# Sending expert rows back to their tokens by scatter, in a mixture-of-experts stage with capacity

### What does this kernel compute?

```python
def _L0_ffn_ref(inputs, gate_weight, ln_gamma, ln_beta, wi, wo, ...):
    ...
    tokens = inputs.reshape(-1, H)
    residual = tokens
    tokens = _layer_norm(tokens, ln_gamma, ln_beta)
    ...
    logits = tokens.astype(jnp.float32) @ gate_weight.astype(jnp.float32).T
    probs = jax.nn.softmax(logits, axis=-1)
    top1 = jnp.argmax(logits, axis=-1)
    onehot = jax.nn.one_hot(top1, E, dtype=jnp.int32)
    rank_e = jnp.cumsum(onehot, axis=0) - onehot
    rank = jnp.sum(rank_e * onehot, axis=-1)
    keep = rank < CAPACITY
    weight = jnp.take_along_axis(probs, top1[:, None], axis=-1)[:, 0]
    weight = (weight * keep).astype(tokens.dtype)
    slot = jnp.where(keep, rank, 0)
    dispatch = jnp.zeros((E, CAPACITY, H), tokens.dtype)
    dispatch = dispatch.at[top1, slot].add(tokens * keep[:, None])
    h = jax.nn.gelu(jnp.einsum('ech,ehi->eci', dispatch, wi), approximate=False)
    expert_out = jnp.einsum('eci,eih->ech', h, wo)
    combined = weight[:, None] * expert_out[top1, slot]
    out = (residual + combined).reshape(inputs.shape)
    return out
...
x = x + _L0_ffn_ref(_layernorm(x, axis=-1), ...)
```

### What was edited?

A row of tokens becomes 129 numbers long: 128 features and the token's number. Rows go to `slots_in` and come back with that number; slots that no token fills carry numbers from 2048 on, stored with the zeros. Behind each expert, GpSimd scatters its two tiles of rows to `tokens_out` in DRAM at the numbers that came back. `tokens_out` has its first 2048 rows set to zero ahead of the stage. When all 16 scatters have landed, SyncE loads the 2048 rows in order with four plain DMAs, and VectorE updates x in four groups, each behind its load. The store to `slots_out`, the gather numbers and the gathers are gone.

```diff
--- before.py
+++ after.py
@@ -694,7 +694,8 @@
     TRASH = X8 * CAP
     with ExitStack() as ctx:
         m = Memory(nc, ctx, "cm")
-        TK, DS, DT = m.sb("tokens", [128, T, D]), m.sb("dispatched", [128, T, D]), m.sb("dispatchedT", [128, T * 128])
+        TKI, DSI, DT = m.sb("tokens", [128, T, D + 1]), m.sb("dispatched", [128, T, D + 1]), m.sb("dispatchedT", [128, T * 128])
+        TK, DS = TKI[:, :, 0:D], DSI[:, :, 0:D]
         wi, wo = m.sb("wi", [128, X8, I]), m.sb("wo", [128, X8, J, D])
         H = [m.sb(f"hidden{k}", [128, J, CAP]) for k in range(2)]
         gw, ln = m.sb("gateT", [128, X8]), m.sb("ln", [128, 2])
@@ -702,40 +703,38 @@
         before, rev, offs = m.sb("before", [128, 128]), m.sb("rev", [128, X8]), m.sb("offs", [128, X8])
         lg, w1, w2, oh = (m.sb(n, [128, T, X8]) for n in ("logits", "work1", "work2", "onehot"))
         col = m.sb("col", [128, 8, T])
-        idx, gidx = m.sb("idx", [128, T], i32), m.sb("gather_idx", [128, T], i32)
-        zrow, trash = m.sb("zrow", [128, D]), m.sb("trash_row", [128, T])
+        idx, home = m.sb("idx", [128, T], i32), m.sb("home_idx", [128, T], i32)
+        trash = m.sb("trash_row", [128, T])
         norm = NormTiles(m)
-        slots_dram = nc.dram_tensor("slots_in", (TRASH + 128 * T, D), fp32, kind="Internal").ap()
-        eout_dram = nc.dram_tensor("slots_out", (TRASH + 128, D), fp32, kind="Internal").ap()
+        slots_dram = nc.dram_tensor("slots_in", (TRASH + 128 * T, D + 1), fp32, kind="Internal").ap()
+        home_dram = nc.dram_tensor("tokens_out", (128 * T + TRASH, D), fp32, kind="Internal").ap()
         s, own = NormSems(m), m.sem("dve_own")
         loaded, w_loaded, const, zero, zeroed, logit, expd, chose, ranked, routed = (m.sem(n) for n in (
             "loaded", "w_loaded", "const", "zero", "zeroed", "logits", "exp", "chosen", "ranks", "routed"))
-        sent, back, turned, dt_out, up, act_out, down, eo, eo_out, got, added, trashed, dve_up = (m.sem(n) for n in (
-            "sent", "back", "turned", "dispT", "up", "hidden", "down", "expert_rows", "stored", "gathered", "added", "trashed", "dve_up"))
+        sent, back, turned, dt_out, up, act_out, down, eo, returned, homed, added = (m.sem(n) for n in (
+            "sent", "back", "turned", "dispT", "up", "hidden", "down", "expert_rows", "returned", "homed", "added"))
+        got = [m.sem(f"got{n}") for n in range(4)]
         def fetch(sp):
             sp.dma_start(gw[:, :], p["gateT0"]).then_inc(loaded, 16)
             sp.dma_start(ln[:, :], p["ln_cols"]).then_inc(loaded, 16)
             sp.wait_ge(zero, 2)
-            sp.dma_start(slots_dram[0:TRASH, :].rearrange("(t p) d -> p t d", p=128), TK[:, :, :]).then_inc(zeroed, 16)
-            sp.dma_start(eout_dram[TRASH:TRASH + 128, :], zrow[:, :]).then_inc(zeroed, 16)
+            sp.dma_start(slots_dram[0:TRASH, :].rearrange("(t p) d -> p t d", p=128), TKI[:, :, :]).then_inc(zeroed, 16)
+            sp.dma_start(home_dram[0:128 * T, :].rearrange("(t p) d -> p t d", p=128), TK[:, :, :]).then_inc(zeroed, 16)
             sp.dma_start(wi[:, :, :], p["wi"].rearrange("e h i -> h e i")).then_inc(w_loaded, 16)
             sp.dma_start(wo[:, :, :, :], p["wo"].rearrange("e (j i) h -> i e j h", i=128)).then_inc(w_loaded, 16)
 
         nc.gpsimd.memset(TK[:, :, :], 0.0).then_inc(zero, 1)
-        nc.gpsimd.memset(zrow[:, :], 0.0).then_inc(zero, 1)
+        nc.gpsimd.iota(TKI[:, :, D], pattern=[[128, T]], base=128 * T, channel_multiplier=1, allow_small_or_imprecise_dtypes=True).then_inc(zero, 1)
         norm_block(nc, c, "n2", fetch)
         bank = [m.ps(f"bank{q}") for q in range(8)]
         with nc.Block() as block:
             @block.sync
             def _(sp):
                 sp.wait_ge(sent, 16 * T)
-                sp.dma_start(DS[:, :, :], slots_dram[0:TRASH, :].rearrange("(t p) d -> p t d", p=128)).then_inc(back, 16)
-                for e in range(X8):
-                    sp.wait_ge(eo, e + 1)
-                    rows = eout_dram[CAP * e:CAP * e + CAP, :].rearrange("(t p) d -> p t d", p=128)
-                    sp.dma_start(rows, DS[:, SL * e:SL * e + SL, :]).then_inc(eo_out, 16)
-                sp.wait_ge(eo_out, 16 * X8)
-                sp.wait_ge(zeroed, 32)
+                sp.dma_start(DSI[:, :, :], slots_dram[0:TRASH, :].rearrange("(t p) d -> p t d", p=128)).then_inc(back, 16)
+                sp.wait_ge(returned, 16 * T)
+                for n in range(4):
+                    sp.dma_start(TK[:, 4 * n:4 * n + 4, :], home_dram[512 * n:512 * n + 512, :].rearrange("(t p) d -> p t d", p=128)).then_inc(got[n], 16)
 
             @block.gpsimd
             def _(pool):
@@ -746,18 +745,22 @@
                 nc.gpsimd.affine_select(out=before[:, :], in_=c.ones[:, :], compare_op=ALU.is_gt, fill=0.0,
                                         base=0, pattern=[[1, 128]], channel_multiplier=-1).then_inc(const, 1)
                 norm_pool(nc, pool, c.half, norm, s)
+                pool.wait_ge(zeroed, 32)
+                nc.gpsimd.iota(TKI[:, :, D], pattern=[[128, T]], base=0, channel_multiplier=1, allow_small_or_imprecise_dtypes=True).then_inc(const, 1)
+                pool.wait_ge(const, 3)
                 pool.wait_ge(routed, 1)
-                pool.wait_ge(zeroed, 32)
                 pool.wait_ge(s.normed_act, 4)
                 for t in range(T):
                     nc.gpsimd.indirect_dma_start(out=slots_dram, out_offset=bass.IndirectOffsetOnAxis(ap=idx[:, t:t + 1], axis=0),
-                                                 in_=TK[:, t, :], in_offset=None).then_inc(sent, 16)
-                pool.wait_ge(eo_out, 16 * X8)
+                                                 in_=TKI[:, t, :], in_offset=None).then_inc(sent, 16)
                 pool.wait_ge(sent, 16 * T)
-                for t in range(T):
-                    nc.gpsimd.indirect_dma_start(out=TK[:, t, :], out_offset=None, in_=eout_dram,
-                                                 in_offset=bass.IndirectOffsetOnAxis(ap=gidx[:, t:t + 1], axis=0)).then_inc(got, 16)
-                pool.wait_ge(got, 16 * T)
+                pool.wait_ge(homed, 1)
+                for e in range(X8):
+                    pool.wait_ge(eo, e + 1)
+                    for k in range(SL * e, SL * e + SL):
+                        nc.gpsimd.indirect_dma_start(out=home_dram, out_offset=bass.IndirectOffsetOnAxis(ap=home[:, k:k + 1], axis=0),
+                                                     in_=DS[:, k, :], in_offset=None).then_inc(returned, 16)
+                pool.wait_ge(returned, 16 * T)
 
             @block.vector
             def _(dve):
@@ -804,20 +807,19 @@
 
                 link(nc.vector.tensor_tensor(col[:, 0, :], col[:, 6, :], trash[:, :], ALU.subtract))
                 link(nc.vector.tensor_tensor(col[:, 0, :], col[:, 0, :], col[:, 5, :], ALU.mult))
-                nc.vector.tensor_tensor(idx[:, :], col[:, 0, :], trash[:, :], ALU.add)
-                link(nc.vector.tensor_scalar(col[:, 1, :], col[:, 6, :], -float(TRASH), None, ALU.add))
-                link(nc.vector.tensor_tensor(col[:, 1, :], col[:, 1, :], col[:, 5, :], ALU.mult))
-                nc.vector.tensor_scalar(gidx[:, :], col[:, 1, :], float(TRASH), None, ALU.add).then_inc(routed, 1)
+                nc.vector.tensor_tensor(idx[:, :], col[:, 0, :], trash[:, :], ALU.add).then_inc(routed, 1)
 
                 link(nc.vector.tensor_tensor(c.X[:, :, :], c.X[:, :, :], c.XN[:, :, :], ALU.add))
                 for q in range(4):
                     dve.wait_ge(turned, q + 1)
                     nc.vector.tensor_scalar(DT[:, 512 * q:512 * q + 512], bank[q][:, :], ln[:, 0:1], ln[:, 1:2], ALU.mult, ALU.add).then_inc(dt_out, 1)
+                nc.vector.tensor_copy(home[:, :], DSI[:, :, D]).then_inc(homed, 1)
                 for e in range(X8):
                     dve.wait_ge(down, e + 1)
                     nc.vector.tensor_copy(DS[:, SL * e:SL * e + SL, :], bank[6 + e % 2][:, 0:SL * D].rearrange("p (t d) -> p t d", d=D)).then_inc(eo, 1)
-                dve.wait_ge(got, 16 * T)
                 for t in range(T):
+                    if t % 4 == 0:
+                        dve.wait_ge(got[t // 4], 16)
                     last = nc.vector.scalar_tensor_tensor(out=c.X[:, t, :], in0=TK[:, t, :], scalar=col[:, 3, t:t + 1], in1=c.X[:, t, :],
                                                           op0=ALU.mult, op1=ALU.add)
                 last.then_inc(added, 1)
```

### Where does the old version spend its time?

The page is one execution under the profiler, slowest core; times in us unless marked ns, Lnnn a source line. Parts: engine busy times, 40 slices in busy tenths (PEclk is TensorE's granted clock), DMA queues, the critical chain, the costliest instruction groups (busy, mean ns, idle before and its releaser), DMA issues. The chain is left out here.

```text
span 2303.7 us, 52683 instructions
## 1 busy us (share of the span) xinstructions
PE 1972.4 (86%) x21353; PEld 1522.4 (66%) x21576; DVE 1413.6 (61%) x4247; ACT 1013.7 (44%) x1956; POOL 922.9 (40%) x668
## 2 busy tenths in 40 slices
PE   0899898998965333899999999999999999777998
PEld 0798898998964231466666666666666666575665
DVE  1678878778765222666666666666666665644444
ACT  0334434344331111466666666666666666312221
POOL 0667768677641336333443334433344331030000
PEclk9999999998986665799999999999999999857999
DMA  8006115051003124556655556544665441002000
GB/s 258 1 1 202 29 59 172 2 186 45 1 2 93 43 56 109 132 125 144 144 118 120 124 144 144 121 119 123 144 144 121 120 107 44 18 2 62 1 1 19
DMA packets 118802, 207.33 MB, mean 90 GB/s; under 512 B 12672, under 2 KB 77216, under 8 KB 118560
## 3 DMA queue, kind: packets, MB, share of 16 engines
q1 hardware_dynamic: 117536, 201.86, 34.1%
q0 software_dynamic: 1024, 2.10, 0.4%
HBM read 117.82 MB, written 4.26 MB: 53 GB/s over the span
## 5 line engine op out<-in xcount | busy, mean ns | idle before, releaser
L1206 DVE CUSTOM_DVE_ANT_0 ma_masked_scores<-ma_scores,ma_mask_bias 128x512 bf16<-128x512 f32 (+1 forms) x1024 | 558.6, 573 | 344.4 <-PE ma_scores L1127 341.4
L1274 ACT ACTIVATE ma_eT<-ma_scoresT 128x512 f32<-128x512 f32 (+1 forms) x832 | 481.0, 596 | 168.9 <-PE ma_scoresT L1146 147.1
L1146 PEld LDWEIGHTS ma_scoresT<-ma_q_blocks,ma_k_stack 99*128 99x128 bf16 (+1 forms) x3328 | 259.0, 99 | 177.2 <-issue 20.7
L1127 PE MATMUL ma_scores<-ma_k_stack,ma_q_blocks 96*128 96x512 bf16 (+1 forms) x1024 | 338.6, 342 | 11.1 <-DMA ma_k_stack<-ma_k_parts 3.7
L1146 PE MATMUL ma_scoresT<-ma_q_blocks,ma_k_stack 99*128 99x128 bf16 (+1 forms) x3328 | 322.4, 218 | 13.1 <-issue 0.7
L546 PE MATMUL sa_scores<-sa_qT,sk_ctxT 128*128 128x64 f32 x2496 | 295.0, 280 | 1.1 <-ACT sa_qT L393 1.1
L546 PEld LDWEIGHTS sa_scores<-sa_qT,sk_ctxT 128*128 128x128 f32 x2496 | 293.1, 198 | 1.9 <-ACT sa_qT L393 1.9
L1073 POOL CAST ma_k_parts<-ma_k_rest 128x1601 bf16<-128x1601 f32 x32 | 48.6, 1518 | 553.3 <-DVE ma_k_rest L1196 553.3
L1144 PE MATMUL ma_scoresT<-ma_eyes,ma_mask_bias 128*128 128x512 bf16 (+1 forms) x609 | 231.2, 380 | 0.0
L1157 PE MATMUL ma_sums<-ma_eT,ma_v 128*17 128x128 f32 x6656 | 219.4, 274 | 0.0
L1082 POOL TENSOR_SCALAR ma_mask_bias<-ma_mask_raw 128x1601 bf16<-128x1601 int32 x32 | 180.3, 5634 | 63.5 <-PE ma_scoresT L1146 63.1
(11 more groups left out here) (282 smaller groups left out, 3031.5 us busy)
## 6 DMA issues: line engine op xcount, KB each, us to landing
ma_k_stack<-ma_k_parts SPq DMA_DIRECT2D x384, 200.1 KB, 4.3
sk_ctxT<-in_ctxT SPq DMA_DIRECT2D x32, 800.5 KB, 6.9
ma_ctxT<-in_ctxT SPq DMA_DIRECT2D x32, 800.5 KB, 6.9
ma_mask_raw<-in_mask SPq DMA_DIRECT2D x64, 400.2 KB, 6.5
sk_pn<-in_ctx SPq DMA_DIRECT2D x32, 768.0 KB
ma_q_stack<-ma_k_stack SPq DMA_DIRECT2D x12, 256.0 KB
tm_w<-in_ew SPq DMA_DIRECT2D x24, 128.0 KB
cm_wi<-in_wi SPq DMA_DIRECT2D x1, 2048.0 KB, 10.3
```

Source lines behind the costliest of these rows:

```text
L1127: nc.tensor.matmul(S1[r % 2][:, 0:w], Q[k][0:ROWS, 4 * a + j, :], KS[k][0:ROWS, 4 * a + j, o:o + w], start=True, stop=True).then_inc(score ...
L1146: last = nc.tensor.matmul(out[0:h, 128 * j:128 * j + 128], KS[kb][0:ROWS + 3, 4 * av + j, 128 * ch:128 * ch + h], Q[kb][0:ROWS + 3, 4 * av ...
L1206: nc.vector.tensor_tensor_reduce(out=masked[r % 2][:, 0:w], in0=S1[r % 2][:, 0:w], in1=mb[k][:, o:o + w], scale=1.0, scalar=-3e38, op0=ALU ...
L1274: nc.scalar.activation(ET[g % NE][0:h, :], S2[g % 3][0:h, :], ACT.Exp).then_inc(exped, 1)
```

### How fast was the old version?

| what | us |
|---|---|
| median of three runs | 2309.05 |
| the profiled execution | 2305.45 |
| its span | 2303.7 |
| busy: TensorE, VectorE, ScalarE, GpSimd | 1972.4, 1413.6, 1013.7, 922.9 |
| zero store to `slots_in` issued | at 722.65 |
| first scatter of tokens | at 756.99 |
| load of the dispatched rows issued | at 780.29 |
| TensorE starts on the dispatched rows | at 786.49 |
| first expert's rows copied out | at 795.60 |
| last expert's rows copied out | at 825.38 |
| first gather | at 827.90 |
| updates of x | 849.57 to 853.86 |

### What was predicted before the run?

One chain of transfers and vector work bounds the stage. Its end moves from 853.86 to 836.6 us, 17.3 us earlier; with zero store, longer rows and dropped vector work, net about 16.5: 2292.5 us, range 2288.5 to 2297.

### Did it help?

Run time went down by 0.75%.

| | before | after |
|---|---|---|
| median of the timed runs, us | 2309.09 (2308.87 to 2309.17) | 2291.55 (2290.01 to 2294.20) |
| ratio | | 0.9925, 95% interval 0.9908 to 0.9943 |
| the profiled execution, us | 2305.45 | 2291.18 |
| its span, us | 2303.7 | 2289.4 |

The forecast was 2292.5 us with a range from 2288.5 to 2297.

What follows compares the result with a forecast made beforehand.

Steps and rivals of the forecast that it cites:

- The end of the stage: After the last copy out of PSUM: two scatters, landing, loads and last updates end at 836.6 us, 17.3 us earlier.
- The sum: For the stage's end, 825.8 + 1.25 + 2.2 + 6.2 + 1.1 = 836.6 us; after costs, net about 16.5 us gained.
- a quarter of the updates: At the stage's end, behind the plain loads: the last updates of x, about 1.1 us.
- The way to slower: Sixteen expert-row scatters at 3.00 us each end the stage near 858, for about 2313 us; chance of slower 0.03.
- The second zero store: Ahead of the stage: another 1 MB of zeros; two end near 733.3 against vector start 732.08, costing up to 1.2 us.
- The longer rows: At the load of dispatched rows: 516-byte rows may lengthen it by a microsecond.
- The three vector operations that went: Ahead of the routing: three short vector operations are dropped, worth under a microsecond.

### Why was the prediction right, and where its steps were not?

**The main cause.** The kernel is 17.5 us faster (ratio 0.9925) because the issue of the transfers that bring expert rows back to their tokens no longer stands behind the last expert. GpSimd issues one such transfer every 1.25 to 1.27 us whether it gathers or scatters; sixteen gathers had to wait for all experts, while a scatter needs only its own expert's rows. With the scatters held back until all eight experts were done, and nothing else altered, the kernel took 2310.35 us, level with the kernel before (ratio 1.0007). This run shows that the hidden issue carries the gain and that the exchange of gathers for scatters and plain loads does not.

**The end of the stage: right, with misses that nearly cancel.** The sum said that 28.06 us from the last copy out of PSUM to the last update would become 10.8; it became 11.29. Two scatters end the chain; the first begins 0.28 us after the copy, which the sum left out, and the load is issued 2.25 us after the second began (2.2 forecast). The updates start 2.84 us later, as the first of four loads lands. The last landing that VectorE had to wait for came 5.31 us after the issue, where 6.2 was forecast, and behind it was left not a quarter of the updates, 1.1 us, but half, 2.19 us. The Trainium skill (DMA: Bandwidth & Descriptors, Anatomy of one DMA) puts the fixed cost of a DMA that GpSimd issues at about 2.0 us, most of it the wait for the receipt of the last write. The 2.2 us from a scatter's start to its landing agree. The same section of the Trainium skill fits the time as that plus the bytes at 436 GB/s; for 1 MB that would be an estimate of 4.4 us. The single 1 MB load that SyncE issued here, in rows of 512 bytes, took 6.37 us, so the measurement and not that fit was the right figure for the sum.

**Splitting the load: a small part.** With one load in place of four the stretch was 14.49 us in place of 11.29 and the kernel took 2294.94 us. By the trace, a fifth of the 16.77 us that the end gained comes from the split, with updates of x behind each quarter.

**The way to slower did not come.** The forecast's way to a slower kernel priced each scatter of expert rows at 3.00 us, which the first scatter to `slots_in` had taken before. Every scatter of expert rows took 0.95 to 0.96 us, the first of them too, which came after 17.73 us of idle time. A duration that one row shows once was no price for all sixteen.

**The second zero store: the right size, by two routes.** Up to 1.2 us was forecast for the start of the stage, 1.05 was measured. The forecast had the two stores follow each other and end near 733.3. They ran side by side (the first landed 8.3 us after its issue, where the one before the change took 5.3), and the second landed 10.1 us after its issue, at 733.4, where VectorE started at 733.37. Only 0.3 us ahead of that the barrier had let GpSimd go (first work at 733.05 in place of 732.07), since SyncE was held 5.81 us in issuing the weights behind two zero stores. By this trace, taking away the wait for the landing alone would have gained an estimated 0.3 us, and shortening the long issue alone nothing.

**What the sum lacked: the gate matmuls.** The 32 matmuls that make the logits took 7.00 us in place of 4.77. The forecast had TensorE only wait at the two ends of the stage, so the sum had no term for them, but they stand on the path: VectorE waited 7.09 us for them in place of 4.86. The trace puts this at 2.23 us, more than the zero store that the sum did have. Granted clock (the last column but two) in the stretch of the gate, before:

```profile
743.00:748.00 5.00, 4.77 (x32) 4.67 (x32) 0.18 (x1) 0.00 (x0) 0.00 (x0) 0.75 0.01 3
```

and after:

```profile
744.20:751.40 7.20, 7.00 (x32) 6.90 (x32) 0.11 (x2) 0.00 (x0) 0.00 (x0) 0.50 0.22 62
```

So TensorE ran all of them at 1.2 GHz after the change, and part of them at 2.4 GHz before. In all four traces in which the second zero store stood ahead of the stage the gate took 7.0 us; in the four others (two of the kernel before, two with that store moved) it took 4.77 to 5.49. With the store moved into the stage the whole stage took 115.91 us in place of 118.4 to 119.0, so the trace puts the cost of that store, clock included, at 2.5 to 3.1 us. Why the clock stays low there is open. A late start alone is not the reason: with the store issued behind the weights the stage began 9 us later still, and the gate took 5.22 us. Eight traces show that the store ahead of the stage and the slow gate go together, not how, and chance is not excluded. The timed runs do not confirm the cost either: with the store moved the kernel took 2291.86 us, without 2287.91, with intervals that overlap. The Trainium skill (TensorE: Matmul & The Clock Gate, Part 1) has the low clock as the state at rest, which activity lifts, and says that the number of matmuls at the low clock at a kernel's start differs from run to run. In the middle of this kernel the traces show the same: the gate of the kernel before took 4.77 us in one execution and 5.49 in another.

**The longer rows: wrong sign.** A microsecond was set aside for loading rows of 516 bytes in place of 512. The load landed in 5.8 us in place of 6.2, so no run shows a cost of the longer rows. From the slot numbers to TensorE's start it took 0.68 us less, not more: the first scatter took 0.58 us less and the load 0.39, the gaps around them 0.29 more. Why the first scatter is shorter is not shown.

**The three vector operations that went: nothing.** They were priced at under a microsecond. The first scatter began 0.89 us after the slot numbers were ready, and 0.82 us after them before the change, so their 0.5 us were not gained; what GpSimd waits for there stays open.

**The total was better than its steps, and partly by luck.** The sum said 16.5 us net: 17.3 at the end of the stage, less the second zero store and the longer rows, plus under a microsecond of vector work. At the size that it gave them (1.2 and 1 us) these terms leave 15.1 to 16.1, so the sum did not come out of its own terms. The two traces that the sum can be held against differ by 14.1 us in the stage. The timed 17.5 us are more because the profiled execution of before was 3.6 us under its timed median. In another profiled execution of that kernel the stage took 135.96 us in place of 133.14, 17.0 us more than after the change; where the rest of the 3.6 us lies is not shown. The forecast of 2292.5 us lay 1 us from the measured 2291.55, but it had missed 2.2 us of cost and worked from an execution that was quicker than most, and the two misses offset each other.

### What carries over to other kernels?

Where a gather must wait for all producers and a scatter only for its own, compare not the two transfers, which cost about the same here, but where their issue lies: with fourteen of the sixteen issues under the experts the end of the stage took 11.29 us, with all sixteen after them 29.23. Price what a change adds ahead of a barrier both by its landing and by how long it holds the issuing queue, since a long issue on one engine keeps all engines at the barrier. And take a second execution of the kernel before into account when a sum of a few microseconds is read from one trace.

### What did the runs show of the hardware that was not expected?

- The issue of a plain DMA is not always short: SyncE was held 5.81 us for `wi` behind two zero stores (1.25 us behind a 1 MB and a 64 KB one), and 14.09 us for a 1 MB store of zeros behind 4 MB of weights, where its source, one small tile read sixteen times, is not ruled out as the reason.
- Thirty executions of the kernel before on one chip lay between 2303.64 and 2312.59 us. Within this stage two profiled ones differed by 2.8 us, 2.6 of it in the gate and the experts, where TensorE's granted clock differed: the first expert's eight matmuls took 1.97 us at 1.00 in one and 3.75 at 0.50 in the other.
- The first indirect DMA of the stage took 2.42 to 3.00 us, every later one 0.94 to 0.99, also after idle times of 17 to 51 us.
